# Splitting the exponentials of an attention step one head to three, in place of two to two

### What does this kernel compute?

```python
allowed = (adj > 0) | (jnp.swapaxes(adj, 1, 2) > 0) | eye
scores = jnp.einsum('bhqd,bhkd->bhqk', q * scale, k)
scores = jnp.where(allowed[:, None], scores, -jnp.inf)
attn = jax.nn.softmax(scores, axis=-1)
ctx = jnp.einsum('bhqk,bhkd->bhqd', attn, v)
```

### Which lines change?

The first exponential of a step reads and writes the bank of head 0 alone, the second the banks of heads 1, 2 and 3. TensorE raises the semaphore `s_scores` behind the mask products of head 0 and of head 3, where before it did behind those of head 1 and of head 3. The number of signals and of instructions of a step stays as it was.

```diff
--- before.py
+++ after.py
@@ -1466,11 +1466,11 @@
 
                 def exps(g, n):
                     i = STEPS * g + n
-                    for pair in range(2):
-                        act.wait_ge(s_scores, 2 * i + pair + 1)
-                        if i >= 2 and pair == 0:
+                    for part, heads in enumerate((slice(0, 1), slice(1, GROUP))):
+                        act.wait_ge(s_scores, 2 * i + part + 1)
+                        if i >= 2 and part == 0:
                             act.wait_ge(s_pv, i - 1)
-                        nc.scalar.activation(probs[:, i % 2, 2 * pair:2 * pair + 2, :], sc[:, 2 * pair:2 * pair + 2, :], ACT.Exp, scale=SCALE).then_inc(s_probs, 1)
+                        nc.scalar.activation(probs[:, i % 2, heads, :], sc[:, heads, :], ACT.Exp, scale=SCALE).then_inc(s_probs, 1)
 
                 def context_out(g, u):
                     act.wait_ge(s_pv, STEPS * g + T * (u + 1))
@@ -1677,7 +1677,7 @@
                             b = slice((c + a) % GROUP * SPAN, ((c + a) % GROUP + 1) * SPAN)
                             last = nc.tensor.matmul(sc[c * SPAN:(c + 1) * SPAN, a, :], negident[b, b], barred[b, kt, qh * HALF:(qh + 1) * HALF],
                                                     start=False, stop=True)
-                        if a % 2:
+                        if a in (0, GROUP - 1):
                             last.then_inc(s_scores, 1)
 
                 def contexts(i):
```

### What did one profiled run look like?

How to read it: one execution, slowest core, us unless ns; L and a number is a source line. 1 busy time by engine, 2 the same in 40 slices (tenths; PEclk the granted TensorE clock), 3 DMA queues, 4 the chain that set the end, 5 groups by cost and what they waited for, 6 DMA issues and landing times.

```text
span 1251.6 us, 28391 instructions
## 1 busy us (share of the span) xinstructions
PE 1022.8 (82%) x10526; PEld 381.5 (30%) x10526; DVE 838.7 (67%) x3110; ACT 797.7 (64%) x1014; POOL 737.4 (59%) x741
## 2 busy tenths in 40 slices
PE   0136687588995879999999999999999999999774
PEld 0022331133321323243333333433343334333222
DVE  8866887758878576888788878887365525232424
ACT  1221257567863667788778877887768766875541
POOL 4776677557777777777777777777777620000000
PEclk9996789899998889999999999999999999999996
DMA  6533335516342524352436243522242210000000
GB/s 190 166 70 106 95 102 159 147 36 137 97 119 64 154 78 131 100 137 76 130 100 137 77 132 103 136 76 77 57 86 66 68 44 26 17 4 10 10 2 16
DMA packets 95154, 110.73 MB, mean 88 GB/s; under 512 B 17080, under 2 KB 75968, under 8 KB 94976
## 3 DMA queue, kind: packets, MB, share of 16 engines
q1 hardware_dynamic: 68352, 62.67, 16.5%
q0 software_dynamic: 22816, 44.61, 15.4%
q10 hardware_dynamic: 3808, 1.19, 0.4%
HBM read 91.10 MB, written 12.85 MB: 83 GB/s over the span
## 4 chain that ended last, share of the span: by engine, by line
PE 59%; ACT 14%; DVE 11%; POOL 6%; issue 6%; DMA 2%; DVEq 0%; SPq 0%; POOLq 0%
PE sc L1674 20%; ACT probs L1473 13%; PE cb L1694 11%; PE sc L1678 7%; PE m L1737 4%; PE m L1745 4%; POOL nb_low L715 3%; POOL nb_low L693 2%; PE m L1581 2%; PE m L1604 2%; PE sc L1716 2%; DVE cand L828 1%; PE m L1724 1%; PE m L1767 1%; PE m L1768 1%
## 5 line engine op out<-in xcount | busy, mean ns | idle before, releaser
L1473 ACT ACTIVATE probs<-sc 128x1024 f32<-128x1024 f32 x512 | 496.5, 1022 | 252.4 <-PE sc L1678 249.4
L693 POOL DMA_INDIRECT nb_low<-h_rows,lsorted x474 | 468.7, 989 | 173.0 <-issue 129.4
L1694 PE MATMUL cb<-probs,va 128*17 128x512 f32 x2048 | 271.6, 602 | 3.8 <-ACT probs L1473 3.4
L1674 PE MATMUL sc<-q_near,k_g 32*128 32x512 f32 x1024 | 147.4, 645 | 31.9 <-ACT probs L1473 28.8
L1674 PE MATMUL sc<-q_far,k_g 32*128 32x512 f32 x1024 | 150.5, 658 | 21.4 <-ACT probs L1473 21.0
L1014 DVE TENSOR_REDUCE agg<-nb_low 128x128 f32<-128x1024 f32 (+10 forms) x58 | 96.4, 1662 | 56.5 <-DMA nb_low<-h_rows,lsorted 30.5
L1678 PE MATMUL sc<-barred,negident 32*32 32x512 bf16 x4096 | 112.1, 388 | 0.0
L828 DVE MAX8 cand<-keys 128x8 f16<-128x128 f16 x512 | 105.3, 278 | 2.2
L715 POOL DMA_INDIRECT nb_low<-h_rows,first_lists x80 | 79.9, 999 | 41.4 <-issue 22.8
L1465 ACT ACTIVATE barred<-m 128x512 bf16<-128x512 f32 x128 | 73.4, 610 | 41.7 <-PE m L1609 41.7
L1678 PEld LDWEIGHTS sc<-barred,negident 32*32 32x32 bf16 x4096 | 35.2, 88 | 198.5 <-issue 198.5
(11 more groups left out here) (181 smaller groups left out, 1426.2 us busy)
## 6 DMA issues: line engine op xcount, KB each, us to landing
adj_t<-in_adj_dram SPq DMA_DIRECT2D x64, 512.0 KB
nb_low<-h_rows,lsorted POOLq DMA_INDIRECT x474, 2.8
xh<-in_x_dram SPq DMA_DIRECT2D x8, 512.0 KB
h_rows<-xh SPq DMA_DIRECT2D x8, 512.0 KB
hl<-h_rows SPq DMA_DIRECT2D x8, 512.0 KB
x<-in_x_dram SPq DMA_DIRECT2D x16, 256.0 KB
out_dram<-h2T SPq DMA_DIRECT2D x16, 256.0 KB, 2.5
ag<-pooled_rows SPq DMA_DIRECT2D x7, 512.0 KB
```

The costliest lines, as they stand in the source:

```text
L693: pool.indirect_dma_start(out=dst, out_offset=None, in_=h_rows[0:(f + 1) * (N + 1), :], in_offset=bass.IndirectOffsetOnAxis(ap=lsorted[:, ...
L1473: nc.scalar.activation(probs[:, i % 2, 2 * pair:2 * pair + 2, :], sc[:, 2 * pair:2 * pair + 2, :], ACT.Exp, scale=SCALE).then_inc(s_probs, 1)
L1674: nc.tensor.matmul(sc[:, a, :], k[part, :], q[part, :], start=True, stop=False)
L1694: last = nc.tensor.matmul(cb[a * SPAN:a * SPAN + VW, :], va[:, u % 2, a, kt, :], probs[:, i % 2, a, :], start=(kt == 0), stop=(kt == T - 1))
```

### How fast was the old version?

| | before |
|---|---|
| median of 3 runs | 1251.53 us (1248.22 to 1252.4) |
| profiled execution: time, span | 1253.36 us, 1251.6 us |
| PE busy | 1022.8 us (82%) |
| ACT busy | 797.7 us (64%) |
| DVE busy | 838.7 us (67%) |
| POOL busy | 737.4 us (59%) |
| exponentials (L1473) | 512 instructions, 496.5 us, 1022 ns each |
| mask products (L1678) | 4096 instructions, 112.1 us, 388 ns each |
| one-bank reads by ScalarE for `barred` (L1465) | 128 instructions, 73.4 us, 610 ns each |
| mean granted clock of TensorE | 0.952 |

### What happened to the run time?

Run time stayed within half a per cent, down by 0.23%.

| | before | after |
|---|---|---|
| median of 20 runs each | 1250.73 us (1247.96 to 1253.59) | 1247.93 us (1244.37 to 1249.94) |
| ratio, 95% interval | | 0.9977 (0.9968 to 0.9985) |
| profiled execution: time, span | 1253.36, 1251.6 us | 1248.18, 1246.5 us |
| exponentials, busy | 496.5 us | 496.8 us |
| mean granted clock of TensorE | 0.952 | 0.955 |

The kernel became 2.9 us faster, 1.9 to 4.0 us by the interval (the ratio times 1250.7 us): a small gain, within 0.3%.

A forecast was written before the change was run, and what follows sets the result against it. The prediction took the alternation of TensorE and ScalarE over single score banks to bound 80 of 256 steps, and TensorE's own work the others. Sum: 1251.5 - 1.0 = 1250.5 us, range 1246.5 to 1254.

The forecast's parts named there:

- A single score buffer makes the two engines alternate: Attention stage: single score banks make TensorE and ScalarE wait for each other; elsewhere TensorE's own work ends last.
- Sixteen mask products run side by side: Mask products of a step: the first two take 0.39 us, all sixteen 0.43 us, not one head after another.
- The rival: Mask products: heads' masks really end 0.09 us apart, so 80 steps give 7 us, 1244 us; no separate chance stated.
- Four products fewer are worth 12 ns: First exponential's wait: four mask products instead of eight, starts about 3 ns apart, so 12 ns sooner.
- The exponentials hold 13% of the chain, so 80 of 256 steps pay: ScalarE's exponentials in the chain: about 163 us, 160 instructions of 1.02 us, so 80 steps gain.
- ScalarE's work stays the same, 0.50 + 1.02 + 0.42 = 1.94 us: Exponential pair: one-bank read occupies 0.50 us, three-bank read 1.02 + 0.42 us, in sum 1.94 us as before.
- The forecast way to a slower kernel: Second exponential: three-bank read costs 0.05 us more than estimated, 4 us in 80 steps, 1255.5 us; chance of slower 0.04.
- The sum, 1.0 us: Whole kernel: 12 ns sooner in each of 80 steps gains 1.0 us.
- its limit if all 256 steps paid, 3 us: Whole kernel: the 12 ns gained in all 256 steps instead of 80 would be 3 us.

The follow-up runs named there:

- second comparison: The changed kernel run again, unaltered, on one chip beside the kernel before: 1247.31 us (6 runs), ratio 0.9962.

### Why was the prediction right in direction and too small in size?

The time fell from 1250.73 to 1247.93 us, ratio 0.9977 (0.9968 to 0.9985), and in a second comparison the ratio was 0.9962 (0.9949 to 0.9975). The main cause is the earlier first signal: ScalarE starts its first exponential 0.446 us after the first mask product instead of 0.480 us, and about 135 of 256 steps, in which neither engine waits for anything but the other (loop steps below), are shorter by 0.033 us each. All times of steps here are read from one profiled execution of each kernel, two of the changed one. With the signal put back behind head 1 and the uneven split kept, the kernel took 1252.41 us beside 1252.08 us of the kernel before, ratio 1.0004 (0.9991 to 1.0016), and 120 steps in the middle took 467.71 us where the kernel before took 467.72 us.

- **A single score buffer makes the two engines alternate, and an earlier exponential helps only where that loop sets the end: right.** In steps 72 to 192 and 224 to 255 (of 256, counted from 0) all the gain lies in loop steps, 2.16 us in 66 and 0.57 us in 17; the other 68 steps together moved by 0.01 us. TensorE's granted clock was 1.00 in both stretches, before and after.
- **Sixteen mask products run side by side, so the heads' masks don't end one after another in any large way: right.** The rival had 0.09 us between heads. The measured distance is 0.033 us.
- **Four products fewer are worth 12 ns, from starts 3 ns apart: mis-sized, it is 33 ns.** The step took the spacing of recorded starts, (0.43 - 0.39) us over the products between, for the spacing of the signals. With the signal behind the 4th, 8th, 12th and 16th product ScalarE started 0.446, 0.480, 0.513 and 0.548 us after the first product, so a product ahead of the signal costs 8.5 ns. The recorded starts and ends account for 3.3 ns of it. The other 5.2 ns lie between the recorded end of the product that signals and the moment the semaphore was raised, 28, 49, 69 and 90 ns for the four places; ScalarE started 23 ns after the signal in all of them. Since the ends of products are modelled, no run here shows what fills that time. The Trainium skill, page "TensorE: Matmul & The Clock Gate", section "The cost: per-tile semaphore tail", gives a tail behind packed products that grows by 4.7 ns for each tile. The trace agrees in the growth, 5.2 ns; an estimate by that page of the Trainium skill, if the tiles up to the signal are what counts, is 4.7 + 3.3 = 8.0 ns for a product. The same section of the Trainium skill adds 26.3 ns for each increment. The trace agrees: behind the 16th product the signal was raised 0.549 to 0.550 us after the first product where an earlier product had signalled too, and 0.524 us where it was the only one to signal, 26 ns sooner. That didn't touch the first exponential, which in every kernel waits for the first signal alone. The whole tail for 16 tiles and one increment is 126 ns in that section of the Trainium skill, and here it measured 90 ns from the modelled end.
- **The exponentials hold 13% of the chain, so 80 of 256 steps pay: mis-sized, it is about 135.** In the kernel before, from 500 to 960 us, the chain gives the exponentials 14.2%, 65 us or some 33 steps of 1.95 us, while nearly the same stretch (its steps 72 to 192) holds 66 loop steps, and all of them became shorter. The reason stands in the rows below this list for one step: in a loop step whose other TensorE work ends at about the time of the exponentials, the chain follows whichever recorded end is later, and the end of a product is a modelled one that the next product need not wait for. In the kernel before, the recorded end of TensorE's other work is the later one in 31 of the 66 loop steps, about the number that the chain left out.
- **ScalarE's work stays the same, 0.50 + 1.02 + 0.42 = 1.94 us: right.** The pair took 1.94 us after the change, and the three-bank exponential at most 1.49 us, mostly 1.44 to 1.45 us, as the terms 1.02 + 0.42 had it. The forecast way to a slower kernel, a dearer three-bank read, didn't occur (its price of 4 us over 80 steps, added to the sum of 1250.5 us, would have made 1254.5 us and not 1255.5 us).
- **The sum, 1.0 us: too small by a factor of three to five.** 135 x 0.033 = 4.5 us. The first comparison gave 2.9 us (1.9 to 4.0), the second 4.8 us (3.1 to 6.4); 4.5 us lies in the second and just above the first. What is left between them is not settled. It may lie outside those two stretches: the first 72 steps took 335.4 us in the profiled execution of the kernel before, 331.8 and 332.1 us in two executions of the changed kernel, and 334.5, 333.1 and 332.6 us with the signal behind head 1, 2 and 3, in no order of the signal. Steps 192 to 224 took 0.92 us more than before in one execution of the changed kernel, in which a single step lost 1.25 us, and 0.59 us less in the other. So the 5.1 us between the two profiled spans must not be read as the gain either. That 1247.93 us lies within the forecast 1246.5 to 1254 us is owed to the width of that range and not to its sum: the measured 2.9 us is almost what the prediction had as its limit if all 256 steps paid, 3 us, and the 4.5 us lie beyond it.

The timeline of the changed kernel around such a step, and its chain there:

```profile
1091.63 1.94 ACT L1473 ACTIVATE probs<-sc 128x512 f32<-128x512 f32 x2 [1.08 <-PE sc L1678]
...
1093.26 0.39 PE L1609 MATMUL m<-ident,m 128*128 128x128 fp8e5 x4
...
1093.62 0.31 PEld L1674 LDWEIGHTS sc<-q_near,k_g 32*128 32x128 f32 x8 [0.15 <-ACT probs L1473]
1093.62 0.71 PE L1674 MATMUL sc<-q_near,k_g 32*128 32x512 f32 x4
```

```profile
1091.25 0.36 PE sc L1678 x16
1091.62 0.98 PE cb L1694 x8
...
1093.42 0.22 PE m L1609 x4
1093.64 1.12 PE sc L1674 x8
```

The exponentials end at 1091.63 + 1.94 = 1093.57 us, and the next scores start 0.05 us later, at 1093.62 us, as in every loop step; the weight load names the exponential as its releaser. The products before them end by the record at 1093.26 + 0.39 = 1093.65 us, after the scores have begun, so they can't have held them up. The chain still goes through those products and gives the exponentials nothing. Yet the step runs from 1090.11 to 1093.62 us, 3.51 us, and keeps the gain.

### What carries over to other kernels?

Where two engines alternate over one buffer, the place of a signal among packed products is a real term, if a small one: here 8.5 ns for a product, times the number of loop steps. Count those steps by the distance from the release to the start that it allows, not by the engine's share of the chain, which here named only about half of them. When a change is smaller than the spread of whole executions, compare the same stretch of steps in both traces: 120 steps agreed to 0.01 us where only the split differed, and showed 2.2 us where the signal had moved. Don't hang an awaited signal on the last product of a pack if an earlier one would do: here it came over 50 ns late in about a quarter of the steps, for which the sum per product has no term.

### What did the runs show of the hardware that was not expected?

**A signal behind the last of the sixteen products often comes late.** With both signals raised there, the first exponential usually started 0.548 us after the first product, but in 65 of 256 steps later than 0.60 us, up to 0.9 us and more. The traces keep the moment at which the semaphore was raised, and it shows where the delay arises. In 58 of the 65 steps the signal itself came more than 50 ns later than its usual 0.524 us, with TensorE at its full clock, and with two exceptions ScalarE started its usual 23 ns after it. In one such step, with GpSimd at work, the signal came 0.859 us after the first product and the exponential at 0.88 us. TensorE wasn't held up: its next product started at the usual 0.365 us in all but one of the steps with a late signal. Of the other seven steps five had slower mask products (four of them at half the granted clock), and in two ScalarE started late behind a signal in time.

The last signal was late as often where another product had signalled first, though there it is nearly always hidden, as the second exponential starts some 0.5 us or more after the first. Of about 250 steps of each kernel it came more than 50 ns late in 45 of the kernel before, in 55 and 36 of two executions of the changed kernel, and in 45, 53 and 60 with the first signal behind head 1, 2 and 3. The first signal was late by as much in none behind the 4th product, in none and one behind the 8th (without and with the uneven split), and in 9 behind the 12th.

No late signal stands in the last 32 steps, where GpSimd is idle and the DMA engines nearly so; there every last signal came within 2 ns of its usual time. What delays the others was not tried.
